# An embedding-interaction tower on eight cores: each looked-up table one step earlier, the first ahead of all gathered units

### What does this kernel compute?

```python
e = stack([tbl_f[ids[:, f]] for f in range(32)], axis=1)   # 2048 x 32 x 256, tables of 1000, 1250 or 12500 rows
dots = einsum('bnd,bmd->bnm', e, e)
z = dots[:, iu, ju]                                        # 496 pairs i < j
h = concatenate([z, dense_ctx], axis=1)                    # 512 wide
h = maximum(h @ W_top1 + b_top1, 0.0)                      # 512 -> 512
h = maximum(h @ W_top2 + b_top2, 0.0)                      # 512 -> 256
y = h @ W_top3                                             # 256 -> 1
```

### What does the change do?

LOOK_AT says ahead of which step's unit a table is looked up. The tables move from steps 1, 3, 5, 7, 9 to 0, 2, 4, 6, 8, so that no unit is turned before the first table. DOTS_FROM goes from 9 to 8, and with it everything that is worked out from it: the quads of each step, FIRST_DONE (15 before, 14 after) with the stages of the first tile behind it, and which engine copies which unit (of units 0 to 8 VectorE takes 6 and 8 in place of 7; it took 7 and 9 up to unit 9).

```diff
-LOOK_AT = {2 * n + 1: (2 * n, 2 * n + 1) for n in range(N_LOOK)}
-DOTS_FROM = 2 * N_LOOK - 1
+LOOK_AT = {2 * n: (2 * n, 2 * n + 1) for n in range(N_LOOK)}
+DOTS_FROM = 2 * N_LOOK - 2
 QUADS_A_STEP = 5
```

### What did one profiled run look like?

One profiled execution on the slowest core, in us unless ns is written; L12 is line 12 of the kernel. 1 busy time (PEld: TensorE's weight loads), 2 busy tenths in 40 slices (PEclk: granted clock), 3 DMA queues, 4 the chain that ended last, 5 costly groups with the idle time before them and its releaser, 6 DMA issues.

```text
span 113.3 us, 1810 instructions; the slowest of 8 cores (111.3 to 113.3 us)
## 1 busy us (share of the span) xinstructions
PE 102.6 (91%) x682; PEld 93.4 (82%) x682; DVE 38.7 (34%) x94; ACT 36.9 (33%) x108; POOL 72.9 (64%) x117
## 2 busy tenths in 40 slices
PE   3994159999999999999989999999999999977992
PEld 3983147889878888898879999999999989975990
DVE  0007800034323223010025363648714354447321
ACT  4400020026035035042222545376534165544021
POOL 4788988888888888898888888888889300000000
PEclk9999555799999999999999999999999999999999
DMA  5698999999999972233222332233223300000000
GB/s 56 194 231 208 223 233 250 205 249 207 255 215 379 365 240 75 64 97 94 85 65 81 93 93 72 75 93 93 78 69 93 93 0 0 6 0 0 0 0 0
DMA packets 4382, 13.96 MB, mean 123 GB/s; under 512 B 1763, under 2 KB 1764, under 8 KB 3621
## 3 DMA queue, kind: packets, MB, share of 16 engines
q1 hardware_dynamic: 1782, 6.78, 25.0%
q0 software_dynamic: 2592, 7.08, 22.2%
HBM read 13.85 MB, written 0.00 MB: 122 GB/s over the span
## 4 chain that ended last, share of the span: by engine, by line
PE 81%; DMA 11%; ACT 2%; POOL 1%; issue 1%; DVE 1%
PE bank L369 33%; PE dots_ps L385 26%; PE xt_ps L342 11%; DMA X<-joined,rows_sb 9%; PE bank L411 7%; PE bank L423 3%; DMA ids_sb<-ids 2%; PE bank L431 1%; POOL X L321 1%; ACT Z L604 1%; PE dots_ps L356 1%; ACT XT L604 1%; PE xt_ps L402 0%; DVE XT L489 0%; DVE T L529 0%
## 5 line engine op out<-in xcount | busy, mean ns | idle before, releaser
L321 POOL DMA_INDIRECT X<-joined,rows_sb x54 | 51.5, 954 | 15.3 <-POOL pace L319 13.6
L369 PE MATMUL bank<-onehot,stage 125*128 125x256 f32 x160 | 38.0, 399 | 0.0
L369 PEld LDWEIGHTS bank<-onehot,stage 125*128 125x128 f32 x160 | 31.9, 202 | 4.7
L385 PE MATMUL dots_ps<-XT 128*128 128x128 f32 x256 | 31.9, 276 | 1.0 <-DVE XT L489 0.6
L385 PEld LDWEIGHTS dots_ps<-XT 128*128 128x128 f32 x256 | 30.1, 192 | 1.7 <-DVE XT L489 0.8
L513 DVE TENSOR_TENSOR onehot<-dots_ps,row_of 125x1024 f32<-125x1024 f32 x10 | 12.0, 1222 | 28.6 <-PE bank L369 20.2
L342 PE MATMUL xt_ps<-ident,X 128*128 128x128 f32 x108 | 16.5, 280 | 5.1 <-DMA X<-joined,rows_sb 5.1
L319 POOL MEMSET pace<- 128x320 f32 x53 | 20.0, 378 | 0.1
L342 PEld LDWEIGHTS xt_ps<-ident,X 128*128 128x128 f32 x108 | 12.7, 143 | 6.8 <-DMA X<-joined,rows_sb 5.9
L604 ACT ACTIVATE XT<-xt_ps 128x432 f32<-128x432 f32 (+27 forms) x52 | 12.4, 323 | 16.6 <-PE xt_ps L342 15.0
L604 ACT ACTIVATE Z<-dots_ps 32x128 f32<-32x128 f32 x32 | 12.4, 387 | 14.8 <-PE dots_ps L385 12.2
(11 more groups left out here) (35 smaller groups left out, 21.4 us busy)
## 6 DMA issues: line engine op xcount, KB each, us to landing
stage<-tbl SPq DMA_DIRECT2D x5, 896.0 KB
w_sb<-w SPq DMA_DIRECT2D x1, 1024.0 KB
X<-joined,rows_sb POOLq DMA_INDIRECT x54, 11.0
stage<-tbl SPq DMA_DIRECT2D x5, 104.0 KB
w_sb<-w SPq DMA_DIRECT2D x1, 512.0 KB
ids_sb<-ids SPq DMA_DIRECT2D x1, 54.0 KB, 1.8
ids_row<-ids_looked SPq DMA_DIRECT2D x1, 5.0 KB
dense_sb<-dense_ctx SPq DMA_DIRECT2D x1, 16.0 KB
```

Source lines behind the costliest of these rows:

```text
L321: pool.indirect_dma_start(X[:, g % X_RING, :], None, joined, bass.IndirectOffsetOnAxis(rows_sb[:, g:g + 1], 0)).then_inc(gathered[g], 16)
L369: last = pe.matmul(look_ps[n % 2][h], chunk_of(q)[:, r, h * P:(h + 1) * P], onehot[q % ONEHOT_RING][0:TABLE_P, r, :], start=(c == 0 and r ...
L385: last = pe.matmul(dots_ps[g % 2][:, place, :], rows, rows, start=(h == 0), stop=(h == HALVES - 1))
```

### What were the times without the change?

| | before |
|---|---|
| time, median of 3 (lowest to highest) | 115.45 us (115.1 to 115.57) |
| profiled execution: its own time / span of its slowest core | 115.06 us / 113.3 us |
| spans of the 8 cores | 111.3 to 113.3 us |
| TensorE busy | 102.6 us (91%) |
| GpSimd busy | 72.9 us (64%) |
| VectorE / ScalarE busy | 38.7 / 36.9 us |
| chain that ended last | PE 81%, DMA 11%, ACT 2%, POOL 1% |

### What did the forecast say?

TensorE was taken to bound the kernel where the change acts. First look-ups ending 8.5 us sooner, less 1.7, 0.4 and 0.5 us, left about 6 us; forecast 109.8 us, range 108.4 to 112.8.

### What happened to the run time?

New time over old: 0.9529, so faster.

| | before | after |
|---|---|---|
| time, median of 6 | 115.21 us (114.57 to 115.57) | 109.97 us (109.03 to 111.39) |
| ratio after/before | | 0.9529 (95% interval 0.9466 to 0.9592) |
| profiled execution: time / span of its slowest core | 115.06 / 113.3 us | 110.03 / 108.3 us |
| TensorE busy | 102.6 us (91%) | 101.5 us (94%) |
| mean granted clock of the cores, as a share of 2.4 GHz | 0.953 to 0.969 | 0.984 to 1.0 |

A forecast was written before the change was run, and what follows sets the result against it.

The forecast's parts named there:

- the main mechanism: Ahead of the first table: TensorE no longer waits for gathers, so look-ups start at about 10.4 us, not 16.18.
- the sum: First table's look-ups end 8.5 us sooner, less 1.7, 0.4 and 0.5 us given back later; about 6 us left.
- what the first table needs: First look-ups need the first onehot, at about 10.4 us, and the 1.0 MB table, there by about 8.5 us.
- the pause shrinks to 0.5 us, so the clock stays at 2.4 GHz: Before the first table: TensorE's pause shrinks to about 0.5 us, the clock holds, and look-ups run from 10.4 to 17.3 us.
- TensorE waits about 1.7 us for unit 1's second gather: After the first table: unit 1's second gather lands at about 19.5 us, so TensorE waits about 1.7 us.
- The estimate of the landing: Unit 1's second gather, issued at 9 us, lands about 10 us later, at about 19.5 us.
- The rival that the clock made the gain: From a follow-up's forecast: the lower clock behind the pause is the loss removed; about 110 us; no chance given.
- the one unit more that is now turned there: Unit 9 is turned after the dots begin rather than before, 0.4 us owed.
- the first tile's results, for which 0.5 had been allowed: The first tile's turn follows its last dots with about 1.3 us less between; 0.5 us allowed.
- The forecast of slower, by a gather of unit 1 that lands at 25 us: After the first table: TensorE idles 8 us, the clock falls, about 117.5 us; chance of slower 0.05.
- the gathers don't take the gain back at the end: At the end: last gather landed by 90.6 us, unit 26 turned at about 93.9 us in place of 99.85.

### Why was the prediction right?

The prediction said 109.8 us, range 108.4 to 112.8; measured 109.97. The direction, the main mechanism and the size held. Two terms of the sum failed, in ways that belong together. The closeness of 109.8 to 109.97 is in part luck: the sum left about 6 us, the forecast took off 5.65 from 115.45 us, and the traces show 4.98 us up to the turn of the last unit.

**Main cause, shown.** A unit is two gathers of 128 rows, which TensorE turns with four transposes; a table is multiplied whole by onehot rows. TensorE goes through its instructions in program order. Before, unit 0's transposes stood ahead of the first table, so the first table (1.0 MB, landed by 9.85 us on the core of the changed kernel that waited for it longest) and its onehots waited for two small gathers, the second of which had been issued at 4.90 us and landed 10.76 us later. The change starts those look-ups as soon as the first onehot is there: at 10.57 us in place of 16.18, 5.6 us sooner, on the slowest core of each. With the changed kernel's order and unit 0 alone put back ahead of the first table the kernel took 114.89 us, that of the kernel before within 0.4%, where the changed kernel took 109.97. With only the start of the dots put back to step 9 it took 110.34 us, so the rest of the shift carries little or nothing. The wait cost the old order in two ways, by its length and by the lower clock behind it. Of the 5.0 us between the mean spans of a core (112.12 and 107.1 us), about 2 are the clock and about 3 stay where the clock held in both orders (110.05 against 107.11 us).

**Right: what the first table needs.** The prediction had it from the onehots (at about 10.4 us) and from the DMA rate, which left room for the table by 8.5 us. On the slowest core the onehot came last, at 10.57 us. The table was a closer thing than that: on core 2 of the changed kernel TensorE waited 1.43 us for it, until 9.85 us. The rate over all queues gave a bound that was a bit too kind.

**Wrong: "the pause shrinks to 0.5 us, so the clock stays at 2.4 GHz".** The prediction had read that the clock fell about 2 us after TensorE stopped; the granted clock was 0.70 on average from 11.0 to 11.5 us, so it fell at about 11.2 us, 1.3 us after the stop at 9.91. The idle time did shrink, from 3.89 and 1.21 us to 0.62 us, and the granted clock fell all the same on six of the eight cores. On the slowest core it was at 1.2 GHz from about 11.3 to 14.7 us, and the first table took 8.83 us where 6.9 was forecast, 1.9 us more (1.7 more than the 7.14 and 7.17 us on the two cores where the clock held). With three warming transposes in the pause it still fell on a core whose pauses were 0.13 us at most. The old order had the lower clock longer, to about 21.4 us, and its first table took 9.67 us, 0.8 us more than the new order's on its slowest core.

**Wrong in the same place: "TensorE waits about 1.7 us for unit 1's second gather".** On the slowest core it waited for none, because the slow look-ups ended only at 19.4 us, when the gather had landed. On the two cores where the clock held the look-ups took 7.1 us and the wait was there: 1.19 and 1.57 us, until 19.16 and 18.79 us. This is TensorE's timeline of one of them, core 5 of the changed kernel:

```profile
6.54 1.99 PE L356 MATMUL dots_ps<-ids_f,ones 1*128 1x256 f32 x8
9.15 7.14 PE L369 MATMUL bank<-onehot,stage 125*128 125x256 f32 x32 [0.62 <-DMA stage<-tbl]
16.13 1.08 PE L342 MATMUL xt_ps<-ident,X 128*128 128x128 f32 x6
18.79 0.44 PE L342 MATMUL xt_ps<-ident,X 128*128 128x128 f32 x2 [1.57 <-DMA X<-joined,rows_sb]
19.06 7.07 PE L369 MATMUL bank<-onehot,stage 125*128 125x256 f32 x32
```

So the clock loss and the gather wait are not two terms to be added. The second table starts at the later of the two, and both lie near 19 to 20 us. The sum put it at about 19.8 us with one of them, and the trace has 20.11 us with the other. The estimate of the landing, a lag of about 10 us behind the issue at 9 us, was good (18.8 to 19.2 us against 19.5), and it is why the wrong clock cost the forecast next to nothing. The forecast did not know that the one error would hide behind the other limit.

**The rival that the clock made the gain: borne out for two of the five us.** With 18 more transposes in its wait the kernel before took 114.77 us, no faster, but on 14 of the 72 cores of nine executions the clock then held throughout, and those cores took 110.05 us of span on average, against 112.12 us for the kernel before and 107.1 us for the changed one. So the clock alone doesn't bring the old order down to the new one: 3 us are left. And what the new order gains by the clock isn't that it holds, for the changed kernel takes 107.15 us with the loss and 107.11 us without. Its loss is hidden behind the next gather's landing, that of the old order is not: there the gathers of units 1 and 2 had landed when the first table was done (their eight transposes follow it without a wait).

**What was given back.** The second table starts 6.45 us sooner (26.56 to 20.11), the third 5.85 (a wait of 0.39 us for a gather of unit 3, until 29.00 us, which the prediction did not have, and about 0.2 us that I don't assign), the dots 5.84 us (58.54 to 52.70), unit 26 is turned 4.98 us sooner (99.85 to 94.87), and from there to the end the two are alike (13.4 us). Between the dots' start and unit 26 lie 0.44 us for the one unit more that is now turned there, as forecast, and 0.22 us in which TensorE waits to turn the first tile's results, for which 0.5 had been allowed. Another 0.2 us is not assigned.

**The forecast of slower, by a gather of unit 1 that lands at 25 us: not borne out.** It landed at about 19 us on the two cores that waited for it. And the gathers don't take the gain back at the end: DMA traffic ends at about 92 us and unit 26 is turned at 94.87. That slack was about 9 us before and is about 3 us now.

The gathers' lag bears on a rule of the Trainium skill (DMA: Bandwidth & Descriptors, "Queues, rings and completion order"): each DMA engine takes turns between queues a packet at a time, so a gather and a table load that are under way together share the engines. The trace agrees as far as it goes, with 10.76 us for the second gather while the 10 table loads were issued between 1.7 and 7.1 us. No run here varied the packet sizes, or ran the gathers without the table loads.

### What carries over to other kernels?

In an engine that works in program order, put first what has its data first: sort the early work by when its inputs land, not by index. While large loads fill the DMA, a small gather lands late. Here the second gather landed 9.2 to 10.8 us behind the start of its issue and the fourth 10.6 and 11.1 us, so the lag read at the trace's first wait could be carried on to the next unit. For the eighth it had grown to 13.1 to 14.4 us, so it does not carry on for long. Where two limits meet at the same instruction, forecast its start as the later of the two. A gain in one is then worth only what it stands above the other: the full clock was worth about 2 us in the old order and nothing that can be measured in the new one.

### What did the runs show of the hardware that was not expected?

The clock fell in the midst of work. In the changed kernel with the pause filled, core 2's granted clock stood at 1.0 to about 11.1 us, then at 0.5 to about 14.5 us, with TensorE busy but for pauses of 0.13 us in all; the stretches as columns of us, PE busy (records), PEclk, DMA share, GB/s:

```profile
7.80:10.40 2.60, 2.54 (x13) 1.00 0.94 254
10.40:11.20 0.80, 0.73 (x3) 0.92 1.07 292
11.20:14.50 3.30, 3.30 (x9) 0.50 1.02 223
14.50:19.00 4.50, 4.50 (x23) 1.00 1.08 244
```

What goes with it, over the 24 cores of three profiled kernels with the new order (the changed one, the one with the dots from step 9, the one with the pause filled): the clock held on all 8 cores where the spreading of the ids began by 6.75 us, and fell on all 16 where it began at 6.83 us or later. That start follows the end of the 28 warming transposes ahead of it, which took 4.77 us on core 5 of the changed kernel and 6.19 us on core 0. Before the fall on core 2 TensorE had done that spreading (matmuls with one row of 128 loaded, 1.99 us), three transposes (0.56 us) and about 0.6 us of look-ups. Core 0 of the same execution did the same work 1.4 us earlier, and its clock held, so the kind of work alone doesn't decide it. Whether the spreading is a part of the reason was not tried. The Trainium skill (TensorE: Matmul & The Clock Gate, "Part 1: The HAM clock gate") calls the lower clock the default, which activity lifts, and says that the point at which it changes differs from run to run. The runs agree with the second: core 3 of the changed kernel had a mean clock of 1.0 in three executions and of 0.984 in others. The same part of the Trainium skill advises against idle gaps; a fall with pauses of no more than 0.13 us is not what that advice would lead one to expect.
